# A graph network in four layers: one source column of every fourth chunk of layer 0 summed by one-hot products

## The chip, the core and the metric

The kernel runs on one core of one Trainium2 chip. The metric is the device time of one execution in microseconds (us). The core has five engines that the text speaks of: TensorE (PE in the profile, its weight loads PEld), VectorE (DVE), ScalarE (ACT), GpSimd (POOL) and SyncE (SP). Each runs its own list of instructions in order, and they wait for one another by semaphores.

## What is computed

12500 nodes with 48 features, 200000 edges sorted by their target node. Four layers follow one another; each normalizes the nodes, computes a message for every edge from its source (and target) node, and combines the messages of a node's edges. Layer 0 is the one that most of the change touches:

```python
h = jnp.maximum(_layernorm(x, axis=-1), 0.0)
x = x + _L0_gnn_ref(h, edge_index, edge_attr_32, ...)
# in _L0_gnn_ref
tmp = jnp.concatenate([x[dst], x[src], edge_attr], axis=1)
hid = jax.nn.relu(tmp @ W1 + b1)
msg = hid @ W2 + b2
out = jax.ops.segment_sum(msg, dst, num_segments=12500)
```

Layer 1 is a softmax-weighted sum over a node's edges, layer 2 a maximum, layer 3 a mean of messages from two hidden layers. All is float32.

## The kernel before

The edges are padded to 200704 = 392 chunks of 512 (`NCH` = 392). A chunk is a tile of 128 partitions by 4 columns (`TJ`), so the source rows of one chunk come by four indirect gathers, one per column, each of 128 rows of `table[l]`. POOL issues them (line 609), one after the other, for the whole kernel. The buffers `G` (gathered rows), `K` (input of the first product) and `O` (rows out) hold eight chunks (`RING`); a chunk's place in them is its slot, n mod 8. The nodes, 98 blocks of 128 with the node features, also lie normalized in SBUF as `h`.

Layers 0 and 3 (`MLP`) run as a software pipeline. `pipeline` writes the lists of all chunks out for each engine; a stage with lag k works in step s on chunk s - k. For layer 0:

- POOL, ahead of all: four gathers for chunk n, after the transposes of chunk n - 7 (line 604).
- TensorE, in step s: `transpose_rows(s)` (line 863, four transposes of `G` into `pT`), `layer_1(s-1)` (line 875, one product of 512 columns in two passes), `make_rows(s-3)` (line 894, four products in two passes each, every one with its own weight load from `S`).
- ScalarE: `copy_src` (725), `relu_1` (731), `copy_rows` (764).
- VectorE, in step s: `spread_dst(s)` (line 1079, a scan that spreads the target node's row over its edges), then `scan(s-2)` (line 1091, the running sum of hidden rows into `S`).
- SP: loads of masks, edge features and first rows, two chunks at a time, six chunks ahead; stores of finished rows.

`layer_1(c)` writes one of two PSUM banks, and so it waits until `scan(c-2)` has read that bank (line 872). `layer_1`, `spread_dst` and `scan` form the chain within a chunk; POOL comes back into it by line 604 only.

Layers 1 and 2 (`STREAMED`) already take some columns another way. For a picked column nothing is gathered. The index of each of the 128 edges is split into partition, span of ten blocks, and block within the span. VectorE marks a one-hot tile of ten spans by 128 (line 1108); TensorE multiplies it with the nodes of each span (line 825: ten products of 480 or 490 columns, in two passes, added up in one PSUM bank); VectorE multiplies by the block's one-hot (line 1120) and sums over the ten blocks into `G` (line 1134). In layers 1 and 2 that is done for column 3 of every second chunk, 196 picks. In layer 0 all four columns are gathered.

Ahead of layer 0, POOL writes the nodes' rows to the first edge of each node (`first_rows`, line 570), after the gathers of the first eight chunks and before those of the ninth. At the end of a layer POOL gathers the last rows of the nodes (line 628).

Of the kernel before, what the change touches and what calls it, by code (L numbers as in the profile page):

```python
# [48 lines left out]
PICKS_IN_SET = 2  # L49
ROUND = 1.5 * 2.0 ** 23  # L50
# [3 lines left out]
def picks_before(n):  # L54

    return n // RING * len(PICK_SLOTS) + sum(s < n % RING for s in PICK_SLOTS)

# [14 lines left out]
def pipeline(eng, stages, turns, loop_turns=None):  # L72

    loop_turns = turns if loop_turns is None else loop_turns
    for k in range(RING):
        for lag, stage in stages:
            if k >= lag:
                stage(Chunk(0, k - lag))  # L80
    if loop_turns > 1:
        with eng.Fori(1, loop_turns) as turn:
            for k in range(RING):
                for lag, stage in stages:
                    stage(Chunk(turn, k - lag))
    for turn in range(max(loop_turns, 1), turns):
        for k in range(RING):
            for lag, stage in stages:
                stage(Chunk(turn, k - lag))
    for k in range(max(lag for lag, _ in stages)):  # L90
        for lag, stage in stages:
            if k < lag:
                stage(Chunk(turns, k - lag))
# [11 lines left out]
def build(nc, x_in, src_in, dst_in, dst_prev_in, ea0_in, ea3_in, bound_in, w_in,  # L105
# [14 lines left out]
    STREAM = E // QUADS  # L120
# [7 lines left out]
    NP = picks_before(NCH)  # L128
# [4 lines left out]
    assert B % NODE_BLOCKS == 0 and GROUPS % 2 == 0 and NCH % RING == 0  # L133
    assert SPAN * (D + 1) <= CHUNK and NP * SPAN <= 2 * EC and SETS == HALVES >= 4
    assert (B + 1) % SEARCH_STEP == 0 and NQ <= 2 * STEPS - 2

# [4 lines left out]
    prefix = [dram(f"prefix{l}", (E, row_width[l]), f32) for l in range(4)]  # L141
# [5 lines left out]
    pick_row = dram("pick_row", (NP * P,), f32)  # L147
# [3 lines left out]
    with ctx:  # L151
# [48 lines left out]
        chosen_part = e_halves[:, 0:NP * SPAN].rearrange("p (i s) -> p i s", s=SPAN)  # L200
        pick_i = sb("pick_i", [P, 2, NP], i32)
# [19 lines left out]
        pick_x, pick_s, pick_t = (block_spare[:, i * 2 * NP:(i + 1) * 2 * NP].rearrange("p (a i) -> p a i", a=2)  # L221
# [15 lines left out]
        chosen_rows = [H1[:, i, :] for i in range(2)]  # L237
        S = sb("S", [P, 4, CHUNK])
# [4 lines left out]
        ex = sb("ex", [P, NCH, TJ])  # L243
# [14 lines left out]
        pick_sum = pO + [pH1[1], pH2[1]]  # L258
        pQ = [pO, [pH1[1], pH2[1]]]
# [81 lines left out]
        src_copied = per_layer("src_copied", MLP)  # L341
        sets_marked = per_layer("sets_marked", STREAMED)
# [56 lines left out]
        def _(sp):  # L399
# [25 lines left out]
            for l in range(4):  # L425
# [6 lines left out]
                def load_masks(half, l=l):  # L432

                    if half >= HALVES:
                        return
                    if half >= 2:
                        sp.wait_ge(scanned[l], CH // 2 * (half - 1))
                    cols = CH * QUAD * TJ
                    mrow, rows = (decay_row, mask_f) if l == 1 else (restart_row, mask_h)
                    by_stream = mrow.rearrange("(a e) -> a e", a=QUADS)[:, half * cols:(half + 1) * cols]  # L440
                    sp.dma_start(rows[:, 2 * (half % 2), 0:cols],
                                 by_stream.rearrange("a (o e) -> a o e", o=1).to_broadcast([QUADS, QUAD, cols]))\
                      .then_inc(stream_mask_in[half % 2], 16)
# [12 lines left out]
                def store_half(half, l=l, rows_view=rows_view):  # L456

                    sp.wait_ge(turned_out[l], half + 1)
                    first = half % 2 * CH
                    sp.dma_start(rows_view[half * CH:(half + 1) * CH, :, :].rearrange("c p w -> p c w"),  # L460
                                 O[:, first:first + CH, 0:TJ * WIDE]).then_inc(half_stored[half % 2], 16)
# [29 lines left out]

                def store(c, l=l, rows_view=rows_view):

                    if c.at_pair_start:
                        return
                    sp.wait_ge(rows_copied[l], c.n + 1)
                    W = TJ * D
                    sp.dma_start(rows_view[bass.ds(c.n - 1, 2), :, :].rearrange("c p w -> p c w"),
                                 O[:, c.slot - 1:c.slot + 1, 0:W]).then_inc(rows_stored[c.pair], 16)
# [137 lines left out]
        def _(act):  # L637
# [82 lines left out]
            for l in range(4):  # L720
# [22 lines left out]
                def weight_rows(d, l=l):  # L743

                    for n in (2 * d, 2 * d + 1):
# [7 lines left out]
                    for n in (2 * d, 2 * d + 1):  # L753
# [14 lines left out]
                if l in MLP:  # L768
                    pipeline(act, stages[l], TURNS, 1)
                elif l == 1:  # L770
                    in_steps([(0, weight_rows)], DUOS)
# [17 lines left out]
        def _(pe):  # L789
# [56 lines left out]
            for l in range(4):  # L846
# [50 lines left out]
                stages = {0: [(0, transpose_rows), (1, layer_1), (3, make_rows)],  # L897
                          3: [(0, transpose_rows), (1, layer_1), (3, make_rows), (1, layer_2)]}[l]
                pipeline(pe, stages, TURNS, 1)

        @block.vector
        def _(dve):
# [88 lines left out]
            dve.tensor_scalar(last_edge[:, :], end, -1.0, 0.0, ALU.add, ALU.max).then_inc(places_made, 1)  # L991
            dve.wait_ge(places_made, 2)
            link(dve.tensor_scalar(node_id[:, 0:B], end, -1.0, 0.0, ALU.add, ALU.max))
# [26 lines left out]
            def divided(out, data, by):  # L1020
# [14 lines left out]
                                   pick_x[:, 1, :].rearrange("p (i o) -> p i o", o=1).to_broadcast([P, NP, SPAN]),  # L1035
                                   pick_id[:, 0:SPAN].rearrange("p (o s) -> p o s", o=1).to_broadcast([P, NP, SPAN]),
                                   ALU.is_equal))

# [25 lines left out]
            for l in range(4):  # L1064
# [4 lines left out]
                def spread_dst(c, l=l):  # L1069
# [6 lines left out]
                    if not (c.fixed and c.n < RING):  # L1076
# [4 lines left out]
                       .then_inc(dst_spread[l], 1)  # L1081

# [66 lines left out]
                def turn_in(d, l=l):  # L1149

                    if l == 1:
                        dve.wait_ge(weighted[l], d + 1)
                    else:
                        for n in (2 * d, 2 * d + 1):
                            dve.wait_ge(gathered[n % RING], gathered_by(l, Chunk(0, n)))
                    for i in range(2):
                        last = dve.transpose(by_half(pT[d % 2][:, :], i),  # L1157
                                             by_row(G4[:, (2 * d + i) % RING, :, :].rearrange("p j w -> p (j w)")))
# [17 lines left out]
                def turn_out(d, l=l):  # L1176
# [4 lines left out]
                    for i in range(2):  # L1181
# [23 lines left out]
                stages = {0: [(0, spread_dst), (2, scan)],  # L1205
# [3 lines left out]
                if l in MLP:  # L1209
                    pipeline(dve, stages, TURNS, 1)  # L1210
                else:
                    in_steps(stages, DUOS)

# [141 lines left out]
```

## Time and profile before

| | us |
|---|---|
| median of 3 runs (8382.63 to 8385.63) | 8385.4 |
| the profiled execution | 8385.89 |
| its span | 8384.1 |
| layer 0, first transposes to last transposes | 341.5 to 2263.8 |
| layer 1, about | 2278 to 4120 |
| layer 2, about | 4265 to 6006 |
| layer 3, about | 6250 to 8246 |

| engine | busy us | share of the span |
|---|---|---|
| PE (TensorE, matmuls) | 6560.4 | 78% |
| PEld (TensorE, weight loads) | 3959.1 | 47% |
| DVE (VectorE) | 4648.5 | 55% |
| ACT (ScalarE) | 2054.3 | 25% |
| POOL (GpSimd) | 6242.3 | 74% |

All rows below come from the profiled execution. A share over the span is a mean of stages that differ; what a change in one stage is worth is read from that stage. The clock that is listed with TensorE is the granted one, as a share of 2.4 GHz: 1.00 is 2.4 GHz and 0.50 is 1.2 GHz, and a mean between them is a mixture of the two.

### The profile page before, as it was taken

To read this page: it belongs to the slowest core of one execution; us is meant where nothing else is said; L and a number is where in the kernel's file an instruction comes from. 1 tells how busy PE (TensorE), PEld (TensorE's weight loads), DVE (VectorE), ACT (ScalarE), POOL (GpSimd) and SP (SyncE) were. 2 spreads that over 40 slices of the span, in tenths; PEclk is the share of its full clock that TensorE was granted. 3 is DMA by queue.
4 is the path that set the end of the run, shared out by engine and by line. 5 is a ranking of instruction groups with operands and counts; after the bars stand their busy time and mean duration, and the time that the engine had idled before them with its cause. 6 is when DMAs were issued, how large, how long until landed. Compare 5 with 4: busy or idle time off the path is not lost.

```text
span 8384.1 us, 67529 instructions
## 1 busy us (share of the span) xinstructions
PE 6560.4 (78%) x19688; PEld 3959.1 (47%) x19688; DVE 4648.5 (55%) x6187; ACT 2054.3 (25%) x4698; POOL 6242.3 (74%) x6581
## 2 busy tenths in 40 slices
PE   0388878887769999999579999999308898888883
PEld 0266666666534444444234444444106666666662
DVE  5255555555556666666566666666545555555553
ACT  4133333333212222222220000000004444444441
POOL 6777777777677777777767777777777777777776
PEclk9966676767689999999779999999758888888885
DMA  8344444444423333333222222222214444444442
GB/s 297 78 99 99 99 99 99 99 98 100 84 52 73 73 73 73 73 73 73 60 52 65 65 65 65 65 65 65 52 42 91 93 92 93 93 93 93 92 93 43
DMA packets 1021532, 702.95 MB, mean 84 GB/s; under 512 B 584034, under 2 KB 928788, under 8 KB 1021044
## 3 DMA queue, kind: packets, MB, share of 16 engines
q1 hardware_dynamic: 793216, 481.65, 20.7%
q0 software_dynamic: 211856, 174.76, 14.7%
q10 hardware_dynamic: 16100, 42.23, 1.3%
q8 instruction: 167, 2.74, 0.1%
q14 instruction: 193, 1.58, 0.1%
HBM read 460.25 MB, written 237.79 MB: 83 GB/s over the span
## 4 chain that ended last, share of the span: by engine, by line
POOL 71%; issue 23%; DVE 2%; DMA 2%; PE 1%; ACT 1%; ACTq 0%; SPq 0%; POOLq 0%; DVEq 0%
POOL G L609 64%; POOL R L628 4%; POOL first_rows L570 2%; DMA block_dst<-in_dst_dram,block_idx 1%; DVE S L1172 1%; ACT G L756 1%; DMA G<-table,idx 0%; PE pRows L894 0%; DMA first_rows<-zeros 0%; DVE pT L1157 0%; PE pRows L825 0%; PE pOdd L825 0%; PE pT L863 0%; POOL block_dst L579 0%; PE pOdd L875 0%
## 5 line engine op out<-in xcount | busy, mean ns | idle before, releaser
L609 POOL DMA_INDIRECT G<-table,idx x3136 | 2963.3, 945 | 964.2 <-issue 953.4
L609 POOL DMA_INDIRECT G<-table,e_dst x2748 | 2592.9, 944 | 867.0 <-issue 825.9
L1079 DVE TENSOR_TENSOR_SCAN K<-mask_f,K,pT 48x512 f32<-48x512 bf16 x784 | 1008.1, 1286 | 1992.2 <-PE pT L863 1831.8
L894 PEld LDWEIGHTS pRows<-w,S 128*128 128x128 f32 x6272 | 1600.1, 327 | 522.6 <-issue 471.6
L863 PE MATMUL pT<-ident,G 128*112 128x128 f32 x3136 | 649.3, 344 | 1244.7 <-DMA G<-table,idx 899.4
L894 PE MATMUL pRows<-w,S 128*128 128x48 f32 x6272 | 1456.8, 386 | 0.4 <-DVE S L1091 0.4
L863 PEld LDWEIGHTS pT<-ident,G 128*112 128x112 f32 x3136 | 436.4, 166 | 1598.6 <-DMA G<-table,idx 1158.0
L1157 DVE STREAM_TRANSPOSE pT<-G 128x256 f32<-128x256 f32 x784 | 307.6, 438 | 1247.4 <-DMA G<-table,e_dst 634.9
L825 PE MATMUL pRows<-h,K 128*128 128x490 f32 (+1 forms) x1960 | 816.3, 575 | 92.9 <-DVE h L942 85.6
L825 PE MATMUL pRows<-e_all,K 128*128 128x480 f32 (+1 forms) x1920 | 774.1, 563 | 63.9 <-DVE K L1108 63.9
L756 ACT ACTIVATE G<-G,ex 128x49 f32<-128x49 f32 x1568 | 376.9, 324 | 1341.9 <-issue 1313.7
L725 ACT ACTIVATE K<-pT 48x512 f32<-48x512 f32 x784 | 461.2, 588 | 971.1 <-PE pT L863 946.6
L825 PEld LDWEIGHTS pRows<-h,K 128*128 128x128 f32 x1960 | 375.4, 192 | 520.9 <-issue 419.4
L825 PEld LDWEIGHTS pRows<-e_all,K 128*128 128x128 f32 x1920 | 363.6, 191 | 472.6 <-issue 379.7
L875 PE MATMUL pOdd<-K,w 128*128 128x512 f32 (+1 forms) x784 | 562.9, 810 | 0.0
L875 PE MATMUL pEven<-K,w 128*128 128x512 f32 (+1 forms) x784 | 561.2, 807 | 1.5 <-ACT K L725 1.5
L825 PE MATMUL pOdd<-h,K 128*128 128x490 f32 x980 | 497.5, 590 | 78.1 <-DVE G L1108 78.1
L640 ACT ACTIVATE ns<-ns,eps 128x7 f32<-128x7 f32 x56 | 16.1, 299 | 2146.3 <-DVE ns L935 2120.0
L1172 DVE TENSOR_TENSOR_SCAN S<-mask_f,S,pT 128x256 f32<-128x256 f32 (+1 forms) x784 | 526.4, 711 | 0.0
L825 PE MATMUL pOdd<-e_all,K 128*128 128x480 f32 x960 | 465.9, 567 | 60.2 <-DVE G L1108 60.2
L1091 DVE TENSOR_TENSOR_SCAN S<-mask_f,S,pOdd 128x512 f32<-128x512 bf16 x392 | 501.5, 1279 | 17.7 <-ACT pOdd L741 4.0
L1091 DVE TENSOR_TENSOR_SCAN S<-mask_f,S,pEven 128x512 f32<-128x512 bf16 x392 | 501.3, 1279 | 16.2 <-ACT pEven L741 3.3
(169 smaller groups left out, 6599.1 us busy)
## 6 DMA issues: line engine op xcount, KB each, us to landing
mask_f<-same_row SPq DMA_DIRECT2D x392, 256.0 KB, 3.3
prefix<-O SPq DMA_DIRECT2D x196, 512.0 KB, 5.2
G<-first_rows SPq DMA_DIRECT2D x784, 96.0 KB
prefix<-O SPq DMA_DIRECT2D x392, 192.0 KB
G<-table,idx POOLq DMA_INDIRECT x3136
G<-table,e_dst POOLq DMA_INDIRECT x2748
first_rows<-zeros ACTq DMA_DIRECT2D x14, 2688.0 KB, 11.1
K<-in_ea_dram SPq DMA_DIRECT2D x588, 64.0 KB, 2.6
```

The lines of the kernel that those rows point to most:

```text
L609: pool.indirect_dma_start(rows[:, slot, j, 0:widths[l]], None, table[l], bass.IndirectOffsetOnAxis(ap=at[:, n, j:j + 1], axis=0))\
L628: pool.indirect_dma_start(R[:, q % 2, k, 0:row_width[l]], None, prefix[l], bass.IndirectOffsetOnAxis(ap=ends_at[:, b:b + 1], axis=0))\
L725: act.activation(K[0:D, c.slot, :], pT[c.slot % 2][0:D, :], ACT.Copy).then_inc(src_copied[l], 1)
L756: last = act.activation(g, g, ACT.Copy, scale=ex[:, n, j:j + 1])
L825: last = pe.matmul(pick_sum[i % 4][:, 0:(stop - first) * widths[l]], onehot[i % 4][:, g, :], (h if l == 1 else hq)[:, first:stop, :].rearr ...
L863: last = pe.transpose(o[0:rows_T, :, j], G[:, c.slot, j, 0:rows_T], ident[:, :])
L875: pe.matmul(pH1[c.slot % 2][:, :], w[0:k, :], K[0:k, c.slot, :], start=True, stop=True)\
L894: last = pe.matmul(o, s[:, :, j], (w2_0 if l == 0 else w3_3)[:, :], start=True, stop=True)
L1079: dve.tensor_tensor_scan(K[r, c.slot, :], mask_of(c, r), pT[c.slot % 2][r, :], K[r, (c.slot - 1) % RING, CHUNK - 1:CHUNK], ALU.mult, ALU.add)\
L1091: dve.tensor_tensor_scan(S[:, c.slot % 4, :], mask_of(c, slice(0, P)), data, S[:, (c.slot - 1) % 4, CHUNK - 1:CHUNK], ALU.mult, ALU.add)\
L1157: last = dve.transpose(by_half(pT[d % 2][:, :], i), by_row(G4[:, (2 * d + i) % RING, :, :].rearrange("p j w -> p (j w)")))
L1172: last = dve.tensor_tensor_scan(S_duo[:, d % 2, at], mask, pT[d % 2][:, at], S_duo[:, (d - 1) % 2, at.stop - 1:at.stop], op0, op1)
```

## The change

In layer 0, column 3 of every fourth chunk, from chunk 19 to chunk 387, is no longer gathered: 93 picks (`EDGE_PICKS`; slots 3 and 7, none in the first 16 chunks). The steps of one pick for chunk n are spread over the steps before it:

- SP loads the row of span numbers of the pick into a free part of `mask_f` in its step n - 16 (`load_edge_rows`).
- VectorE marks the one-hot tile in step n - 12 (`mark_edge_pick`, into a part of `H1`, which layer 0 doesn't use).
- TensorE sums in steps n - 11 and n - 10, five of the ten groups in each, behind `make_rows` (`sum_edge_pick`, into a PSUM bank that layer 0 doesn't use).
- VectorE multiplies by the block's one-hot in step n - 9, ahead of `spread_dst` (`choose_edge_pick`), and sums into `G` in step n - 8, behind `spread_dst` (`place_edge_pick`).

All chunks n are 3 mod 4, so place and mark fall into one step of VectorE, n mod 4 = 3, where they stand between `spread_dst` and `scan`.

Beside that all loops end at chunk 390 (`NCH` = 391, the last chunk with an edge in it), in all four layers; `pipeline` becomes `by_chunks`, which writes the same steps out for that many chunks; `last_edge` is clamped to the last row; the arithmetic on picks ahead of layer 0 covers 289 picks instead of 196.

```diff
+EDGE_PICK_SLOTS = (3, 7)
+EDGE_PICK_CYCLE = RING // len(EDGE_PICK_SLOTS)
+EDGE_PICK_FIRST = 2 * RING
+def edge_picks(chunks):
+    return [n for n in range(EDGE_PICK_FIRST, chunks) if n % RING in EDGE_PICK_SLOTS]
+def by_chunks(stages, count):
+    in_steps([(lag, lambda n, stage=stage: stage(Chunk(0, n))) for lag, stage in stages], count)
...
-    NCH = E // CHUNK
-    DUOS = NCH // 2
-    HALVES = NCH // CH
+    NCH = src_in.shape[1]
+    DUOS = -(-NCH // 2)
+    HALVES = GROUPS
...
+        H1_all = H1[:, :, :].rearrange("p a n -> p (a n)")
+        edge_onehot = H1_all[:, 0:PICK_GROUPS * P].rearrange("p (g n) -> p g n", n=P)
+        edge_chosen = H1_all[:, PICK_GROUPS * P:PICK_GROUPS * P + SPAN * D].rearrange("p (b d) -> p b d", d=D)
+        edge_sum = pH2[1]
...
         def gathers_of(l, n):
+            if l == 0 and n in EDGE_PICKS:
+                return [j for j in range(TJ) if j != PICK_COLUMN]
...
+                def load_edge_rows(c, l=l):
+                    starts = [max(0, n - RING - 2 * EDGE_PICK_CYCLE) for n in EDGE_PICKS]
+                    if l != 0 or c.n not in starts:
+                        return
+                    i = starts.index(c.n)
+                    if i == 0:
+                        sp.wait_ge(pick_stored, 16)
+                    if i >= 2:
+                        sp.wait_ge(edges_marked, i - 1)
+                    first = (NP + i) * P
+                    sp.dma_start(mask_f[:, 2 * (i % 2), CHUNK:CHUNK + P],
+                                 pick_row[first:first + P].rearrange("(o n) -> o n", o=1).to_broadcast([P, P]))\
+                      .then_inc(edge_row_in[i % 2], 16)
...
-                    pipeline(sp, [(RING, store), (0, load)], TURNS, 1)
+                    by_chunks([(RING, store), (0, load), (0, load_edge_rows)], NCH)
...
+                def sum_edge_pick(c, l=l):
+                    steps = EDGE_PICK_CYCLE - 2
+                    for i, n in enumerate(EDGE_PICKS):
+                        k = c.n - (n - RING - EDGE_PICK_CYCLE) - 1
+                        if not 0 <= k < steps:
+                            continue
+                        if k == 0:
+                            pe.wait_ge(edges_marked, i + 1)
+                            pe.wait_ge(h_made[0], NQ)
+                        for g in range(PICK_GROUPS * k // steps, PICK_GROUPS * (k + 1) // steps):
+                            first, stop = g * SPAN, min((g + 1) * SPAN, B)
+                            last = pe.matmul(edge_sum[:, 0:(stop - first) * D], edge_onehot[:, g, :],
+                                             h[:, first:stop, 0:D],
+                                             start=g == 0, stop=g == PICK_GROUPS - 1)
+                        if k == steps - 1:
+                            last.then_inc(edges_summed, 1)
-                stages = {0: [(0, transpose_rows), (1, layer_1), (3, make_rows)],
+                stages = {0: [(0, transpose_rows), (1, layer_1), (3, make_rows), (0, sum_edge_pick)],
...
-            dve.tensor_scalar(last_edge[:, :], end, -1.0, 0.0, ALU.add, ALU.max).then_inc(places_made, 1)
+            dve.wait_ge(places_made, 1)
+            link(dve.tensor_scalar(node_id[:, 0:B], end, -1.0, 0.0, ALU.add, ALU.max))
+            link(dve.tensor_scalar(node_id[:, 0:B], node_id[:, 0:B], float(NCH * CHUNK - 1), None, ALU.min))
+            dve.tensor_copy(last_edge[:, :], node_id[:, 0:B]).then_inc(places_made, 1)
...
+                def choose_edge_pick(c, l=l):
+                    if c.n + RING + 1 not in EDGE_PICKS:
+                        return
+                    i = EDGE_PICKS.index(c.n + RING + 1)
+                    dve.wait_ge(edges_summed, i + 1)
+                    dve.tensor_tensor(edge_chosen, edge_sum[:, 0:SPAN * D].rearrange("p (b d) -> p b d", d=D),
+                                      chosen_part[:, NP + i, :].rearrange("p (b o) -> p b o", o=1)
+                                      .to_broadcast([P, SPAN, D]), ALU.mult)
+                def place_edge_pick(c, l=l):
+                    if c.n + RING not in EDGE_PICKS:
+                        return
+                    dve.wait_ge(scanned[l], c.n - 2)
+                    dve.tensor_reduce(G[:, c.slot, PICK_COLUMN, 0:D], edge_chosen.rearrange("p b d -> p d b"), AX, ALU.add)
+                def mark_edge_pick(c, l=l):
+                    if c.n + RING + EDGE_PICK_CYCLE not in EDGE_PICKS:
+                        return
+                    i = EDGE_PICKS.index(c.n + RING + EDGE_PICK_CYCLE)
+                    dve.wait_ge(edge_row_in[i % 2], (i // 2 + 1) * 16)
+                    row = mask_f[:, 2 * (i % 2), CHUNK:CHUNK + P]
+                    dve.tensor_tensor(edge_onehot, row.rearrange("p (o n) -> p o n", o=1).to_broadcast([P, PICK_GROUPS, P]),
+                                      span_id.rearrange("p (g o) -> p g o", o=1).to_broadcast([P, PICK_GROUPS, P]),
+                                      ALU.is_equal).then_inc(edges_marked, 1)
...
-                stages = {0: [(0, spread_dst), (2, scan)],
+                stages = {0: [(0, choose_edge_pick), (0, spread_dst), (0, place_edge_pick), (0, mark_edge_pick), (2, scan)],
```

## Rows read from the trace of the kernel before

**Rows 1.** The page: its chain that ended last, and its costliest group.
```profile
POOL 71%; issue 23%; DVE 2%; DMA 2%; PE 1%; ACT 1%; ACTq 0%; SPq 0%; POOLq 0%; DVEq 0%
POOL G L609 64%; POOL R L628 4%; POOL first_rows L570 2%; DMA block_dst<-in_dst_dram,block_idx 1%; DVE S L1172 1%; ACT G L756 1%; DMA G<-table,idx 0%; PE pRows L894 0%; DMA first_rows<-zeros 0%; DVE pT L1157 0%; PE pRows L825 0%; PE pOdd L825 0%; PE pT L863 0%; POOL block_dst L579 0%; PE pOdd L875 0%
...
L609 POOL DMA_INDIRECT G<-table,idx x3136 | 2963.3, 945 | 964.2 <-issue 953.4
```
**Rows 2.** Stretches (columns in the first line): one of layers 0, 1 and 2 each.
```profile
core 0: us, PE busy (x) PEld busy (x) DVE busy (x) ACT busy (x) POOL busy (x), PEclk, DMA share, GB/s
...
400.00:800.00 400.00, 323.46 (x1119) 246.88 (x1118) 205.01 (x160) 126.34 (x240) 302.15 (x322) 0.67 0.47 99
...
2800.00:3500.00 700.00, 661.08 (x1600) 306.00 (x1599) 446.31 (x720) 153.90 (x640) 529.14 (x561) 0.98 0.33 73
...
4300.00:5000.00 700.00, 656.10 (x1635) 309.18 (x1634) 441.85 (x714) 0.00 (x0) 529.05 (x561) 1.00 0.28 64
```
**Rows 3.** POOL's timeline (start, length, what): first and last of 15 gathers.
```profile
2241.71 0.94 POOL L609 DMA_INDIRECT G<-table,idx  x1 [0.30 <-issue]
...
2259.18 0.94 POOL L609 DMA_INDIRECT G<-table,idx  x1 [0.30 <-issue]
```
**Rows 4.** TensorE's timeline: transposes of chunk 16 and of chunk 391.
```profile
389.44 0.65 PE L863 MATMUL pT<-ident,G 128*112 128x128 f32 x4 [0.46 <-DMA G<-table,idx]
...
2263.80 1.10 PE L863 MATMUL pT<-ident,G 128*112 128x128 f32 x4 [2.46 <-DMA G<-table,idx]
```
**Rows 5.** Timeline of layer 0's start: chunk 8, then chunks 10 to 12.
```profile
364.60 0.61 PE L863 MATMUL pT<-ident,G 128*112 128x128 f32 x4
...
370.42 0.60 PEld L863 LDWEIGHTS pT<-ident,G 128*112 128x112 f32 x4
...
370.99 0.30 PEld L875 LDWEIGHTS pOdd<-K,w 128*128 128x128 f32 x2
371.10 1.02 PE L875 MATMUL pOdd<-K,w 128*128 128x512 f32 x2
...
371.53 2.14 PEld L894 LDWEIGHTS pRows<-w,S 128*128 128x128 f32 x8 [0.24 <-issue]
...
375.61 1.28 DVE L1091 TENSOR_TENSOR_SCAN S<-mask_f,S,pOdd 128x512 f32<-128x512 bf16 x1
376.48 0.60 PEld L863 LDWEIGHTS pT<-ident,G 128*112 128x112 f32 x4
...
376.71 0.61 PE L863 MATMUL pT<-ident,G 128*112 128x128 f32 x4
...
377.05 0.30 PEld L875 LDWEIGHTS pOdd<-K,w 128*128 128x128 f32 x2
...
377.41 1.29 DVE L1079 TENSOR_TENSOR_SCAN K<-mask_f,K,pT 48x512 f32<-48x512 bf16 x1 [0.53 <-PE pT L863]
```
**Rows 6.** TensorE's timeline in layer 2: sums of two picks, and gaps before them.
```profile
5330.64 16.05 PE L825 MATMUL pRows<-e_all,K 128*128 128x480 f32 x40 [1.54 <-DVE K L1108]
...
5383.65 1.07 PE L825 MATMUL pOdd<-e_all,K 128*128 128x480 f32 x2 [2.03 <-DVE G L1108]
5384.56 0.97 PE L825 MATMUL pOdd<-e_all,G 128*128 128x480 f32 x2
...
5506.41 17.52 PE L825 MATMUL pRows<-e_all,K 128*128 128x480 f32 x40 [2.55 <-DVE K L1108]
```
**Rows 7.** Groups by line and shape, 4300 to 6000 us (layer 2): VectorE's pick operations.
```profile
L1108 DVE TENSOR_TENSOR K<-mask_f,pEven 128x1280 f32<-128x1280 f32 x141 | 204.5, 1477 | 0.0
...
L1134 DVE TENSOR_REDUCE G<-H 128x48 f32<-128x480 f32 x192 | 171.6, 932 | 0.0
...
L1120 DVE TENSOR_TENSOR H<-pRows,e_halves 128x480 f32<-128x480 f32 x96 | 57.4, 639 | 1.4 <-PE pRows L825 1.4
```
**Rows 8.** TensorE's timeline in layer 0: `layer_1` before and after a gap.
```profile
414.48 1.02 PE L875 MATMUL pEven<-K,w 128*128 128x512 f32 x2
...
419.97 1.00 PE L863 MATMUL pT<-ident,G 128*112 128x128 f32 x4 [2.80 <-DMA G<-table,idx]
420.77 1.91 PE L875 MATMUL pOdd<-K,w 128*128 128x512 f32 x2
```
**Rows 9.** Timeline: VectorE's first operation of layer 0, and one load issued by SP.
```profile
342.75 2.68 DVE L1079 TENSOR_TENSOR_SCAN K<-mask_f,K,pT 48x512 f32<-48x512 bf16 x2 [124.96 <-DMA mask_f<-same_row]
...
389.14 0.42 SPq L488 DMA_DIRECT2D mask_f<-same_row  x1
```

More of the change, by code:

```diff
@@ L69, in __init__ @@
         self.fixed = isinstance(self.n, int)
[L72 to L93, printed above, removed]
+def by_chunks(stages, count):
+    in_steps([(lag, lambda n, stage=stage: stage(Chunk(0, n))) for lag, stage in stages], count)
 def in_steps(stages, count):
@@ L132, in build, with chunks_of, columns_of @@
     ZERO_STEP = next(k for k in (7, 6, 5, 3, 2, 1) if EC // 16 % k == 0)
-    assert B % NODE_BLOCKS == 0 and GROUPS % 2 == 0 and NCH % RING == 0
-    assert SPAN * (D + 1) <= CHUNK and NP * SPAN <= 2 * EC and SETS == HALVES >= 4
+    assert B % NODE_BLOCKS == 0 and GROUPS % 2 == 0 and DUOS == 2 * HALVES
+    assert SPAN * (D + 1) <= CHUNK and NP_ALL * SPAN <= 2 * EC and SETS == HALVES >= 4
     assert (B + 1) % SEARCH_STEP == 0 and NQ <= 2 * STEPS - 2
+    def chunks_of(d):
+        return range(2 * d, min(2 * d + 2, NCH))
+    def columns_of(d):
+        return len(chunks_of(d)) * CHUNK
     dram = lambda name, shape, dt: nc.dram_tensor(name, shape, dt, kind="Internal").ap()
@@ L140, in build @@
     table = [dram(f"table{l}", (N, widths[l]), f32) for l in range(4)]
-    prefix = [dram(f"prefix{l}", (E, row_width[l]), f32) for l in range(4)]
+    prefix = [dram(f"prefix{l}", (NCH * CHUNK, row_width[l]), f32) for l in range(4)]
     first_rows = dram("first_rows", (E + N, D), f32)
@@ L341, in build @@
         src_copied = per_layer("src_copied", MLP)
+        edges_marked = sem("edges_marked")
+        edges_summed = sem("edges_summed")
+        edge_row_in = [sem(f"edge_row_in{i}") for i in range(2)]
         sets_marked = per_layer("sets_marked", STREAMED)
@@ L439, in load_masks @@
                     mrow, rows = (decay_row, mask_f) if l == 1 else (restart_row, mask_h)
-                    by_stream = mrow.rearrange("(a e) -> a e", a=QUADS)[:, half * cols:(half + 1) * cols]
-                    sp.dma_start(rows[:, 2 * (half % 2), 0:cols],
-                                 by_stream.rearrange("a (o e) -> a o e", o=1).to_broadcast([QUADS, QUAD, cols]))\
+                    by_stream = mrow[0:QUADS * STREAM].rearrange("(a e) -> a e", a=QUADS)
+                    first, stop = half * cols, min((half + 1) * cols, STREAM)
+                    sp.dma_start(rows[:, 2 * (half % 2), 0:stop - first],
+                                 by_stream[:, first:stop].rearrange("a (o e) -> a o e", o=1)
+                                 .to_broadcast([QUADS, QUAD, stop - first]))\
                       .then_inc(stream_mask_in[half % 2], 16)
@@ L458, in store_half @@
                     sp.wait_ge(turned_out[l], half + 1)
-                    first = half % 2 * CH
-                    sp.dma_start(rows_view[half * CH:(half + 1) * CH, :, :].rearrange("c p w -> p c w"),
-                                 O[:, first:first + CH, 0:TJ * WIDE]).then_inc(half_stored[half % 2], 16)
+                    first, chunks = half % 2 * CH, range(half * CH, min((half + 1) * CH, NCH))
+                    sp.dma_start(rows_view[chunks.start:chunks.stop, :, :].rearrange("c p w -> p c w"),
+                                 O[:, first:first + len(chunks), 0:TJ * WIDE]).then_inc(half_stored[half % 2], 16)
                 def load(c, l=l):
@@ L743, in weight_rows @@
                 def weight_rows(d, l=l):
-                    for n in (2 * d, 2 * d + 1):
+                    for n in chunks_of(d):
                         act.wait_ge(gathered[n % RING], gathered_by(l, Chunk(0, n)))
@@ L752, in weight_rows @@
                         act.wait_ge(scanned[l], d // 2 * 2 - 2)
-                    for n in (2 * d, 2 * d + 1):
+                    for n in chunks_of(d):
                         for j in range(TJ):
@@ L768, in _ @@
                 if l in MLP:
-                    pipeline(act, stages[l], TURNS, 1)
+                    by_chunks(stages[l], NCH)
                 elif l == 1:
@@ L1153, in turn_in @@
                     else:
-                        for n in (2 * d, 2 * d + 1):
+                        for n in chunks_of(d):
                             dve.wait_ge(gathered[n % RING], gathered_by(l, Chunk(0, n)))
-                    for i in range(2):
+                    for i in range(len(chunks_of(d))):
                         last = dve.transpose(by_half(pT[d % 2][:, :], i),
@@ L1180, in turn_out @@
                         dve.wait_ge(half_stored[d // 2 % 2], ((l - 1) * TURNS + d // 4) * 16)
-                    for i in range(2):
+                    for i in range(len(chunks_of(d))):
                         last = dve.transpose(by_row(O[:, (2 * d + i) % RING, 0:W4]), by_half(S_duo[:, d % 2, 0:CHUNK], i))
@@ L1209, in _ @@
                 if l in MLP:
-                    pipeline(dve, stages, TURNS, 1)
+                    by_chunks(stages, NCH)
                 else:
```

42 lines of the change are left out of this document (24 added, 18 removed).

## The prediction

> **What bounds the kernel now.** I read the page first for the engine that the end hangs on, then the kernel stage by stage, then single steps of layer 0. On the page the chain that ended last is POOL's for 71% of the span, and 64% is the line that issues the gathers; its idle time is all "issue", so nothing holds it up [rows 1]. The table of stretches says where there is room: in layer 0 the matmul engine is busy for 323 of 400 us, at a granted clock of 0.67, so it works mostly at the lower of its two levels, 1.2 GHz; in layers 1 and 2 it is busy for some 94% at about 1.0 (2.4 GHz); VectorE is idle for a third to a half of each [rows 2]. POOL's timeline gives the pace of layer 0: between 2241.71 and 2259.18 lie 14 gathers, all evenly spaced, so one takes 17.47 / 14 = 1.248 us, a chunk of four 4.99, and four chunks 20.0 us [rows 3]. It agrees with the stage as a whole: from the transposes of chunk 16 (389.44) to those of chunk 391 (2263.80) it is 4.998 us a chunk [rows 4].
>
> So a gather less is worth 1.25 us, as long as POOL still sets the pace. The question is whether it does when TensorE takes the work over.
>
> **What is removed.** In layer 0, 93 picks (chunks 19 to 387, every fourth) take one gather each away, and chunk 391 four: 97. In layers 1 and 2 chunk 391 drops three gathers each (its fourth was a pick already), in layer 3 four. Those ten stand on POOL's path at the ends of POOL-paced layers: 10 x 1.248 = 12.5 us. With POOL alone, four chunks of layer 0 would take 15 x 1.248 = 18.7 us.
>
> **What TensorE needs for a step.** At the start of layer 0 eight chunks lie ready, and TensorE runs without waiting for gathers: the weight loads of the transposes start at 370.42 and, two chunks on, at 376.48, so a chunk takes 3.03 us at full clock, again and again from chunk 5 to chunk 15 [rows 5]. The weight loads alone fill that: 0.60 + 0.30 + 2.14 = 3.04. Four chunks: 12.1 us.
>
> **What a pick adds to TensorE.** `sum_edge_pick` issues ten groups, each of two passes, 18 of them with 480 columns and two with 384. In layer 2 two such picks run as 40 matmuls in 16.05 us at full clock [rows 6], so one takes 8.0 us, in two halves of 4.0 behind the `make_rows` of two consecutive steps. 12.1 + 8.0 = 20.1 us for four chunks: more than POOL's 18.7, and as much as the 20.0 of before. So TensorE becomes the bound, and the 121 us (97 x 1.248) that POOL saves in layer 0 are gone before any wait is counted.
>
> Here a rule of the Trainium skill speaks for the change ("Perfetto Trace Analysis", Identifying the Most-Contended Engine): TensorE's matmul busy share is not to be taken for its load, and LDWEIGHTS busy share is one of the two measures to use instead. By it layer 0's loads are busy for 247 of 400 us, room is left, and POOL would go on setting the pace; that result is a rival below. For the plain steps the trace agrees with the rule; in the pick stream it doesn't: loads are busy for 309 of 700 us there, matmuls for 656 [rows 2].
>
> **The wait that VectorE adds.** The list of layer 0 now runs, in the step of chunk m with m mod 4 = 3: `spread_dst(m)`, `place_edge_pick`, `mark_edge_pick`, and only then `scan(m-2)`. TensorE's next `layer_1(m)` waits for that scan (its bank is still being read). There is no slack: in the burst the scan ended at 375.61 + 1.28 = 376.89 and the weight load of the next `layer_1` began at 377.05 [rows 5]. Place is a reduction of 128x480 (0.93 us), mark a comparison of 128x1280 (1.48) [rows 7]; 2.41, less 0.1 for that gap, makes the scan 2.3 us late, and TensorE, in order, stands: behind `layer_1(m)` are queued `make_rows`, the first half of the sum and the next transposes, and with these POOL, which waits for transposes seven chunks back. The half sum follows only behind this wait and can't fill it. `choose_edge_pick` (0.64 [rows 7]) comes before `spread_dst` where m mod 4 = 2; it starts when the sum ends, while TensorE transposes (0.61, and 0.09 to the spread [rows 5]), so it costs nothing; without that cover it would be 0.6 x 93 = 56 us.
>
> 12.1 + 8.0 + 2.3 = 22.4 us for four chunks.
>
> **The clock after that wait.** Before the wait lie `make_rows` and transposes, weight loads mostly. In layer 0 as it is, a gap of 2.80 us after a step at full clock (`layer_1` 1.02 us) is followed by one at the lower level (1.91) [rows 8]. In layer 2 a gap of 2.55 us made the 40 matmuls behind it take 17.52 instead of 16.05 us, 1.5 more [rows 6]. Another, of 2.03 us, is followed by matmuls at full clock. No row shows a gap in this mixture, so its cost has bounds: nothing, and `layer_1` and a whole half sum at the lower level, 0.9 + 4.0 = 4.9 us. I take the two nearest rows together, since here a `layer_1` and a sum stand behind the gap: 0.9 for the one [rows 8], 1.5 for the other [rows 6], 2.4 in all.
>
> 22.4 + 2.4 = 24.8 us.
>
> **Work that hides.** The prologue's pick arithmetic grows from 196 to 289 columns, and two small operations come in ahead of `last_edge`; VectorE idles 124.96 us before layer 0 [rows 9], so nothing. SP gets 93 loads of one row for all partitions, about 0.42 us of issue each [rows 9], and waits ahead of them for a mark made a cycle earlier; behind it queue the store of a finished pair and the loads of one due six chunks (over 30 us) later. The four loops of layers 0 and 3 were unrolled already.
>
> **The sum.** Chunk 8's transposes start at 364.60 [rows 5], unchanged, since the first half sum stands behind them. Then come 93 cycles (chunks 8 to 379) and ten plain chunks at 3.03 that POOL has gathered ahead: transposes of chunk 390 at 364.6 + 93 C + 30.3. What follows the last transposes stays. Against 2263.80 the difference is 93 C - 1868.9 us; for C = 24.8 it is +437.5. With -12.5 from the other layers +425. The profiled execution took 8385.9 us (span 8384.1, 1.8 around it; the median is 0.5 less, no difference): 8811 us.
>
> **The rivals.**
> - *VectorE's order costs nothing*, as if the marks ran in its idle time: C = 20.1, layer 0 unchanged, 8385.9 + 0.4 - 12.5 = 8374. For it: VectorE is idle half of layer 0. Against: that idle time lies behind the scan, and the wait of `layer_1` is on this scan.
> - *POOL goes on setting the pace*: -121 - 12.5 = -133.5, 8252, the faster side. It decides at a plain step of (18.7 - 8.0) / 4 = 2.68 us or less with no wait; weight loads that slip under the sums' matmuls could give it. For it: layer 0's loads are busy for 247 of 400 us only [rows 2]. Against: the burst's 3.03, with the loads one behind the other [rows 5]. It is the result that the rule of the Trainium skill above would give.
> - *The lower clock lasts* through the half sum: C up to 27.3, +670 - 12.5, 9043. For it: layer 0's mean of 0.67 between the levels 0.5 and 1.0 is two thirds of its time there [rows 2]. Against: sums without gaps run at full clock, and the burst of plain steps does.
> - That the change doesn't do what it says would be picks that still gather: I see the column taken out of the list in `gathers_of`, and give it nothing.
>
> **How the numbers follow.** The forecast has 0.80. Its own range runs from C = 22.4 (the clock holds; 8588) to 26.4 (a loss of 4.0: `layer_1` and three quarters of a half sum; 8960); 0.3 us a cycle for the sizes of the steps lowers the one end to 8560. I give 8560 to 8960. Marks for nothing 0.07, POOL 0.05, lasting low clock 0.08 stay outside, 0.20 together. 0.2% is 16.8 us, about what a measurement of this kernel can tell from no change. 8374 is within it. So faster 0.06 (POOL, and a little of the marks), same 0.06, slower 0.88.
>
> **What would show it.** Right: in layer 0 POOL waits for transposes instead of issue; TensorE is busy for 85 to 95% at a clock near 0.9; four chunks take 24 to 26 us; before every fourth `layer_1` stands a gap of about 2.3 us released by VectorE's scan, behind place and mark. Wrong: no such gap (first rival), gathers of layer 0 evenly 1.248 us apart over whole cycles (second), a clock under 0.8 (third). Layers 1 to 3 should each be 3.7 to 5 us shorter and otherwise alike.

## The result: 8810 us, and the profile after

| | before | after |
|---|---|---|
| median us (8 runs each) | 8383.5 | 8809.6 |
| profiled execution us | 8385.89 | 8808.77 |
| its span us | 8384.1 | 8806.9 |

The ratio is 1.0508 with a 95% interval of 1.0497 to 1.052: the change makes the kernel 5.1% slower. The forecast was 8811 us, in a range of 8560 to 8960.

The page of the changed kernel: POOL's share of the chain that ended last, and its costliest group (columns as in [rows 1]).

```profile
POOL 50%; issue 16%; DVE 2%; ACT 1%; DMA 0%; PE 0%; POOLq 0%; DVEq 0%
...
L633 POOL DMA_INDIRECT G<-table,idx x3035 | 2869.7, 946 | 1489.8 <-issue 870.4
```

POOL's share fell from 71% to 50%. Of the gathers from `table,idx` (layers 0 and 3) 101 are gone (3136 to 3035), but their line sat idle for 1489.8 us instead of 964.2, and only 870.4 of it is issue. The waits of the changed kernel between 400 and 2600 us, layer 0, say for whom (waited, for whom: us in total, times, longest):

```profile
POOL G L633 <- PE pT L887: 589.0, 175, 5.8
...
POOL G L633 <- issue: 353.7, 1157, 0.4
...
PE pOdd L899 <- DVE S L1166: 168.1, 88, 1.9
```

POOL now stands for TensorE's transposes (line 887), and TensorE, once in every cycle of four chunks, for VectorE's scan (line 1166) before `layer_1` (line 899): 168.1 us in 88 waits, 1.9 us each. TensorE waits for no gather in this stretch. The stretch of layer 0 that answers to the first of [rows 2]:

```profile
core 0: us, PE busy (x) PEld busy (x) DVE busy (x) ACT busy (x) POOL busy (x), PEclk, DMA share, GB/s
400.00:800.00 400.00, 368.86 (x1218) 244.74 (x1217) 212.59 (x176) 101.26 (x192) 233.18 (x248) 0.86 0.38 82
```

TensorE is busy for 92% at a mean clock of 0.86 (81% and 0.67 before). Its loads are busy for 245 us, no more than before, though it is now the engine that POOL waits for. One cycle in the timeline of the changed kernel, TensorE and VectorE (start, length):

```profile
1510.54 0.97 DVE L1145 TENSOR_REDUCE G<-H 128x48 f32<-128x480 f32 x1
1511.53 1.49 DVE L1154 TENSOR_TENSOR H<-mask_f,pEven 128x1280 f32<-128x1280 f32 x1
...
1511.82 0.61 PE L887 MATMUL pT<-ident,G 128*112 128x128 f32 x4
...
1512.93 1.27 DVE L1166 TENSOR_TENSOR_SCAN S<-mask_f,S,pOdd 128x512 f32<-128x512 bf16 x1
...
1514.35 1.85 PE L899 MATMUL pOdd<-K,w 128*128 128x512 f32 x2 [1.92 <-DVE S L1166]
...
1516.00 1.90 PE L918 MATMUL pRows<-w,S 128*128 128x48 f32 x8
...
1517.69 6.09 PE L934 MATMUL pOdd<-h,H 128*128 128x480 f32 x10
...
1523.62 0.60 PE L887 MATMUL pT<-ident,G 128*112 128x128 f32 x4
...
1526.59 4.10 PE L934 MATMUL pOdd<-h,H 128*128 128x480 f32 x10
...
1530.54 0.60 PE L887 MATMUL pT<-ident,G 128*112 128x128 f32 x4
...
1533.50 0.61 PE L887 MATMUL pT<-ident,G 128*112 128x128 f32 x4
...
1536.75 0.61 PE L887 MATMUL pT<-ident,G 128*112 128x128 f32 x4
```

Place (line 1145) and mark (1154) run ahead of the scan; the scan ends at 1514.20, and TensorE, through with its transposes at 1512.43, begins `layer_1` at 1514.35. Then `layer_1` takes 1.85 us, where it took 1.02 in [rows 5], and the first half of the sum (line 934) 6.09, where the second half takes 4.10. The granted clock of this cycle, piece by piece (columns as above), shows when it falls:

```profile
1512.40:1514.30 1.90, 0.04 (x1) 0.00 (x0) 1.87 (x3) 0.59 (x1) 1.29 (x3) 1.00 0.09 14
1514.30:1517.70 3.40, 3.35 (x11) 2.34 (x11) 2.50 (x2) 0.66 (x1) 2.50 (x3) 0.54 0.77 159
1517.70:1521.40 3.70, 3.70 (x6) 1.80 (x7) 0.00 (x0) 0.33 (x1) 1.88 (x2) 0.50 0.64 168
1521.40:1536.70 15.30, 15.27 (x58) 10.61 (x57) 8.29 (x8) 4.42 (x8) 7.85 (x9) 1.00 0.25 52
```

In the gap it is still 1.00; it falls while `layer_1` runs, stands at 0.50 through `make_rows` and the first part of the half sum, and is back at 1.00 from 1521.4 on, for the rest of the cycle.

From one 887 to the same one of the next cycle it is 1536.75 - 1511.82 = 24.9 us. All 93 cycles together, from the transposes of chunk 8 to those of chunk 380, and then to chunk 390:

```profile
367.25 0.61 PE L887 MATMUL pT<-ident,G 128*112 128x128 f32 x4
...
2679.32 0.61 PE L887 MATMUL pT<-ident,G 128*112 128x128 f32 x4
...
2710.26 0.61 PE L887 MATMUL pT<-ident,G 128*112 128x128 f32 x4
```

(2679.32 - 367.25) / 93 = 24.86 us. The four steps of a cycle take 11.73, 6.91, 2.97 and 3.26 us on the average (the first two carry the halves of the sum). Chunk 8 starts 2.65 us later than in [rows 5]. Where the 423 us of the span went is read from the first gather of last rows of each layer (line 652; 628 before):

```profile
2723.03 0.94 POOL L652 DMA_INDIRECT R<-prefix,last_edge  x1 [25.65 <-DMA prefix<-O]
...
4578.49 0.94 POOL L652 DMA_INDIRECT R<-prefix,last_row  x1 [9.99 <-DMA prefix<-O]
...
6448.33 0.94 POOL L652 DMA_INDIRECT R<-prefix,last_row  x1 [9.88 <-DMA prefix<-O]
...
8672.14 0.94 POOL L652 DMA_INDIRECT R<-prefix,last_edge  x1 [16.20 <-DMA prefix<-O]
```

And in the kernel before:

```profile
2277.69 0.94 POOL L628 DMA_INDIRECT R<-prefix,last_edge  x1 [17.57 <-DMA prefix<-O]
...
4138.88 0.94 POOL L628 DMA_INDIRECT R<-prefix,last_row  x1 [12.02 <-DMA prefix<-O]
...
6014.62 0.94 POOL L628 DMA_INDIRECT R<-prefix,last_row  x1 [10.06 <-DMA prefix<-O]
...
8249.09 0.94 POOL L628 DMA_INDIRECT R<-prefix,last_edge  x1 [22.51 <-DMA prefix<-O]
```

So layer 0 ends 445.3 us later, and layers 1, 2 and 3 give 5.7, 5.9 and 10.7 us back.

### The profile page after: what moved, and what is told of

It reads as the page before. It is cut to its first block, busy times and chain, and to the rows that moved or that the text cites. A ratio compares the mean times of both kernels' runs of the same rounds, so it can differ in the third digit from the quotient of the medians.

```text
span 8806.9 us, 71515 instructions
## 1 busy us (share of the span) xinstructions
PE 7178.9 (82%) x21518; PEld 4224.5 (48%) x21518; DVE 4926.5 (56%) x6460; ACT 2050.2 (23%) x4687; POOL 6141.3 (70%) x6474
## 4 chain that ended last, share of the span: by engine, by line
POOL 50%; issue 16%; DVE 2%; ACT 1%; DMA 0%; PE 0%; POOLq 0%; DVEq 0%
POOL G L633 45%; POOL R L652 4%; POOL first_rows L594 1%; DVE S L1247 1%; ACT G L780 1%; DVE pT L1232 0%; PE pRows L918 0%; DVE G L1209 0%; DMA prefix<-O 0%; DMA R<-prefix,last_row 0%; DVE G L1183 0%; DVE K L1183 0%; DVE O L1257 0%; DMA G<-table,e_dst 0%; DVE H L1195 0%
## 5 line engine op out<-in xcount | busy, mean ns | idle before, releaser
L633 POOL DMA_INDIRECT G<-table,idx x3035 | 2869.7, 946 | 1489.8 <-issue 870.4
L887 PE MATMUL pT<-ident,G 128*112 128x128 f32 x3128 | 527.2, 295 | 879.4 <-DMA G<-table,idx 532.8
L887 PEld LDWEIGHTS pT<-ident,G 128*112 128x112 f32 x3128 | 413.5, 155 | 1267.6 <-DMA G<-table,idx 750.9
L934 PE MATMUL pOdd<-h,H 128*128 128x480 f32 x1860 | 953.1, 668 | 0.0
L899 PE MATMUL pOdd<-K,w 128*128 128x512 f32 (+1 forms) x780 | 501.7, 731 | 177.3 <-DVE S L1166 177.3
L934 PEld LDWEIGHTS pOdd<-h,H 128*128 128x128 f32 x1860 | 414.6, 233 | 419.8 <-issue 419.8
## 6 DMA issues: line engine op xcount, KB each, us to landing
first_rows<-zeros ACTq DMA_DIRECT2D x14, 2688.0 KB, 10.7
```

Of the source, the lines that this page charges most:

```text
L633: pool.indirect_dma_start(rows[:, slot, j, 0:widths[l]], None, table[l], bass.IndirectOffsetOnAxis(ap=at[:, n, j:j + 1], axis=0))\
L887: last = pe.transpose(o[0:rows_T, :, j], G[:, c.slot, j, 0:rows_T], ident[:, :])
L899: pe.matmul(pH1[c.slot % 2][:, :], w[0:k, :], K[0:k, c.slot, :], start=True, stop=True)\
L934: last = pe.matmul(edge_sum[:, 0:(stop - first) * D], edge_onehot[:, g, :], h[:, first:stop, 0:D], start=g == 0, stop=g == PICK_GROUPS - 1)
```

## The experiments

Each kernel is the changed kernel with the edits named there. Ratios are to the kernel before, in runs on the same chip.

### 1. The scan ahead of place and mark

```diff
-(0, choose_edge_pick), (0, spread_dst), (0, place_edge_pick), (0, mark_edge_pick), (2, scan)
+(0, choose_edge_pick), (0, spread_dst), (2, scan), (0, place_edge_pick), (0, mark_edge_pick)
```

> Only the order of VectorE's list in layer 0 changes: the scan stands ahead of place and mark. The changed kernel takes 24.86 us for four chunks of layer 0, of which TensorE stands 1.9 us before every fourth layer_1. Theory (the late scan is a wait of TensorE, and the wait also costs the clock): both go, four chunks take the plain 12.1 and the sum's 8.0, 20.1 to 20.4 us, so 93 x (20.3 - 24.86) = -424: 8385 us (8365 to 8410), and no gap stands before layer_1. Rival 1 (the clock falls because the steps are weight loads mostly, with or without the wait): only the 1.9 go, 93 x 1.9 = 177: 8633. Rival 2 (the wait only moves, the half sum then waits for the late mark): near 8810.

Measured: 8378.3 us, ratio 0.9992 (0.9983 to 1.0001). A stretch of layer 0, and the same place in the cycle:

```profile
1200.00:1600.00 400.00, 399.30 (x1506) 282.76 (x1505) 259.50 (x218) 124.84 (x236) 279.82 (x297) 1.00 0.45 101
```

```profile
1517.72 1.28 DVE L1166 TENSOR_TENSOR_SCAN S<-mask_f,S,pOdd 128x512 f32<-128x512 bf16 x1
1518.92 0.95 DVE L1145 TENSOR_REDUCE G<-H 128x48 f32<-128x480 f32 x1
1519.01 0.61 PE L887 MATMUL pT<-ident,G 128*112 128x128 f32 x4
1519.46 1.02 PE L899 MATMUL pOdd<-K,w 128*128 128x512 f32 x2
1519.79 1.48 DVE L1154 TENSOR_TENSOR H<-mask_f,pEven 128x1280 f32<-128x1280 f32 x1
...
1521.99 4.26 PE L934 MATMUL pOdd<-h,H 128*128 128x480 f32 x10
```

TensorE doesn't stand any more, the clock is 1.00, `layer_1` takes 1.02 and the half sum 4.26 us. A cycle takes 20.22 us. The whole loss of 431 us hung on the place of two VectorE operations in one list; without it TensorE's own work, 99.8% busy, brings layer 0 back to within 12.4 us of before (the first gather of last rows stands at 2290.04 instead of 2277.69), and the shorter layers 1 to 3 more than make up for these. Both rivals of this run are out. Here too the loads are busy for only 283 of 400 us.

### 2. Work in the gap

```diff
+def fill(c):
+    if c.n + RING + EDGE_PICK_CYCLE - 1 in EDGE_PICKS:
+        for _ in range(2):
+            pe.matmul(edge_sum[:, 0:SPAN * D], ident[:, :], h[:, 0:SPAN, 0:D], start=True, stop=True)
-(0, transpose_rows), (1, layer_1), (3, make_rows), (0, sum_edge_pick)
+(0, transpose_rows), (0, fill), (1, layer_1), (3, make_rows), (0, sum_edge_pick)
```

> The changed kernel with two more products of 480 columns (0.8 us each at full clock), whose result nobody reads, between the transposes and the layer_1 that waits for the late scan; the wait itself stays. Theory (the idle gap, not the mixture of work, lets the clock fall): the gap shrinks to about 0.3 us, layer_1 behind it runs in 1.02 instead of 1.85 us and the first half sum in 4.1 instead of 6.1, though more work is done: 93 x 2.7 = 251 less, 8559 us (8540 to 8650). Rival (the clock doesn't hang on this gap): no change where the products fit into the gap, 8810, or up to 93 x 1.6 = 149 more, 8959, where they don't.

Measured: 8574.9 us, ratio 1.0227 (1.0212 to 1.0243). One cycle of it (line 944 is the added work):

```profile
1505.96 1.77 PE L944 MATMUL pOdd<-h,ident 128*128 128x480 f32 x4
1506.61 1.27 DVE L1172 TENSOR_TENSOR_SCAN S<-mask_f,S,pOdd 128x512 f32<-128x512 bf16 x1
...
1508.03 1.10 PE L899 MATMUL pOdd<-K,w 128*128 128x512 f32 x2 [0.29 <-DVE S L1172]
...
1510.63 4.26 PE L934 MATMUL pOdd<-h,H 128*128 128x480 f32 x10
```

More work, and 235 us less time than the changed kernel. The scan is as late as there; only TensorE idles for 0.29 us instead of 1.92 while it waits, and the granted clock of this cycle is 1.00. A cycle takes 22.35 us. Experiment 1 has neither the gap nor the added work, and the same full clock, so it is the gap and not the mixture of work that lets the clock fall. That splits the loss of a cycle: 22.35 - 20.22 = 2.1 us are the wait, and 24.86 - 22.35 = 2.5 us the clock that falls behind it.

### 3. The ends alone

```diff
-return [n for n in range(EDGE_PICK_FIRST, chunks) if n % RING in EDGE_PICK_SLOTS]
+return []
```

> The changed kernel with an empty list of picks in layer 0: all that is left of the change are the loops that end at chunk 390 and the clamp. Theory: 14 gathers less at 1.248 us on POOL's path, 17.5 us: 8366 us. Rival 1 (the ends save more than the gathers, since stores and scans of the last chunk go too; layers 1 to 3 of the changed kernel are 22.5 us shorter instead of 12.5): 8356. Rival 2 (the ends hide behind other work): 8384.

Measured: 8357.9 us, ratio 0.9968 (0.9956 to 0.998), 26.8 us less than before, not 17.5. In its profiled execution the first gather of last rows of layer 0 waits 14.50 us for the store of the layer's rows, where it waited 17.57 before, and that of layer 3 18.80 instead of 22.51:

```profile
2269.02 0.94 POOL L652 DMA_INDIRECT R<-prefix,last_edge  x1 [14.50 <-DMA prefix<-O]
...
8220.80 0.94 POOL L652 DMA_INDIRECT R<-prefix,last_edge  x1 [18.80 <-DMA prefix<-O]
```

So 6.8 us of the surplus lie in the ends of the two layers, behind the last gather. The first rival is right. This run is also the measure of the picks themselves: experiment 1, with every fourth chunk picked in the right order, is 20.4 us slower than the same kernel without picks in layer 0. What it has against the kernel before, 6.4 us and inside its interval, comes from the ends and not from the picks.

### 4. Two of ten groups in each sum

```diff
-for g in range(PICK_GROUPS * k // steps, PICK_GROUPS * (k + 1) // steps):
+for g in range(k, k + 1):
-start=g == 0, stop=g == PICK_GROUPS - 1)
+start=g == 0, stop=g == steps - 1)
```

with the order of experiment 1.

> The scan ahead of place and mark, and of the ten groups of each pick's sum only two are multiplied (the output of layer 0 is then not the reference's): gathers, marks, choices and loads stay, TensorE's part of a pick falls from 8.0 to 1.6 us. Theory (TensorE's sums are what keeps POOL from setting the pace): four chunks need 12.1 + 1.6 = 13.7 us of TensorE, less than POOL's 15 x 1.248 = 18.7, so POOL paces again: layer 0 97 gathers shorter than before, 8384 - 121 - 12.5 = 8250 us (8235 to 8265), POOL waiting for issue only. Rival (something else of the picks bounds, VectorE's list or SP's loads): at or above 8370.

Measured: 8242.8 us, ratio 0.9831 (0.9816 to 0.9846), 142 us less than before, where 134 were expected (the ends' surplus of experiment 3 is in it). POOL's gathers between 400 and 2000 us (line, count, busy, mean, idle before and what ended it):

```profile
L633 POOL DMA_INDIRECT G<-table,idx x1283 | 1210.6, 944 | 391.0 <-issue 381.6 <-PE pT L887 9.5
```

POOL is back at its own pace. All that the picks need beside the matmuls fits; the sums' matmuls are what TensorE has no room for.

### 5. Choose behind the scan as well

```diff
-(0, choose_edge_pick), (0, spread_dst), (0, place_edge_pick), (0, mark_edge_pick), (2, scan)
+(0, spread_dst), (2, scan), (0, choose_edge_pick), (0, place_edge_pick), (0, mark_edge_pick)
```

Place then waits for one scan more (`c.n - 1`).

> Choose, place and mark all stand behind the scan in VectorE's list; still every fourth chunk. With the scan first, but choose ahead of spread_dst, four chunks took 20.22 us and one of the plain steps (n mod 4 = 3) 3.25 instead of 3.0. Theory (choose ahead of spread_dst delays the next scan by a quarter of a microsecond, so it isn't covered as forecast): that step falls to 3.0, 93 x 0.25 = 23 less: 8355 us. Rival (choose is covered, the 3.25 come from elsewhere): 8378.

Measured: 8377.2 us, ratio 0.9991 (0.9982 to 1.0001): no change against experiment 1. The step with n mod 4 = 3 did shrink, from 3.25 to 3.08 us, but the one after it grew from 7.08 to 7.26, and the cycle stayed at 20.21. The forecast of this run missed. The traces show where the 0.2 us went: in experiment 1 `choose_edge_pick` (1512.98 to 1513.64) holds up `spread_dst` and with it a scan that ends at 1516.25, and the weight load of the next `layer_1` starts at 1516.37; here `choose_edge_pick` (1516.63 to 1517.26) holds up the `spread_dst` of the next step, whose scan ends at 1519.87, and the load starts at 1519.99. So the delay moved on by one step and was not removed.

### 6. Only the mark behind the scan

```diff
-(0, choose_edge_pick), (0, spread_dst), (0, place_edge_pick), (0, mark_edge_pick), (2, scan)
+(0, choose_edge_pick), (0, spread_dst), (0, place_edge_pick), (2, scan), (0, mark_edge_pick)
```

> Of the changed kernel's order only the mark moves behind the scan, place stays ahead of it, so the scan is late by 0.97 instead of 2.46 us and TensorE's gap should be about 0.4 instead of 1.9 us. Theory (a long gap lets the clock fall, a short one doesn't): clock 1.00, four chunks 20.2 + 0.4 = 20.65: 8378 + 40 = 8418 us. Rival (any gap that comes again in each cycle lets it fall): 2.2 to 2.8 us a cycle more, 8620 to 8680.

Measured: 8488.7 us, ratio 1.0122 (1.0107 to 1.0138), between the two. The gap is 0.5 us in each cycle:

```profile
1503.48 1.10 PE L899 MATMUL pOdd<-K,w 128*128 128x512 f32 x2 [0.51 <-DVE S L1166]
```

In 76 of 93 cycles the first step then takes 7.1 to 7.8 us, at most 0.8 more than in experiment 1; in 17 it takes 9.5 to 10.4. The granted clock is 1.00 over a first step of 7.8 us (from 1502.4 on) and 0.67 over one of 10.4 (from 1202.0 on): in the long ones the clock falls. In the changed kernel 92 of 93 first steps take over 10.4 us, where experiment 2 needs 9.22. So a gap of 1.9 us costs the clock nearly always, one of 0.5 us now and then: neither answer that was set up beforehand.

### 7. A pick in every eighth chunk

```diff
-EDGE_PICK_SLOTS = (3, 7)
+EDGE_PICK_SLOTS = (7,)
```

> The changed kernel's order, the scan last, but only every eighth chunk takes a pick (46 of them), whose sum is then spread over six steps. Theory (what matters is whether TensorE has room): eight chunks need 8 x 3.03 + 8.0 + 1.9 = 34.1 us of TensorE at full clock against POOL's 31 x 1.248 = 38.7; POOL paces, the wait and what the clock loses fit into the room, 46 gathers less than with the ends alone: 8358 - 57 = 8301 us (8295 to 8330). Rival (with room the clock stays low, 4.2 us a plain step and 16 a sum make 50 us for eight chunks): 8358 + 46 x 10 = 8800 or above.

Measured: 8301.2 us, ratio 0.9901 (0.9886 to 0.9917).

```profile
1200.00:1600.00 400.00, 363.18 (x1351) 263.36 (x1350) 243.53 (x198) 129.80 (x246) 302.50 (x321) 0.91 0.49 104
```

The waits between 400 and 2150 us:

```profile
PE pT L887 <- DMA G<-table,idx: 113.5, 95, 2.9
...
PE pOdd L899 <- DVE S L1166: 21.5, 16, 1.9
```

TensorE still stands for the late scan in 16 of the 45 cycles, and the clock is only 0.91, but it also waits for gathers again, and POOL is busy for 302.5 of 400 us, its own pace ([rows 2]: 302.15). With room on TensorE the same order costs nothing that can be seen: 46 gathers at 1.248 us less than experiment 3 would be 8300.5 us.

### 8. A pick in every fifth chunk, all behind the scan

```diff
-EDGE_PICK_CYCLE = RING // len(EDGE_PICK_SLOTS)
+EDGE_PICK_CYCLE = 5
-return [n for n in range(EDGE_PICK_FIRST, chunks) if n % RING in EDGE_PICK_SLOTS]
+return list(range(EDGE_PICK_FIRST, chunks, EDGE_PICK_CYCLE))
```

with the order of experiment 5.

> Every fifth chunk from 16 takes a pick (75 of them), choose, place and mark behind the scan, the sum spread over three steps. Theory (the better rate is where TensorE just keeps below POOL): five chunks need 5 x 3.0 + 8.0 = 23.0 us of TensorE at full clock against POOL's 19 x 1.248 = 23.7; POOL paces: 8358 - 75 x 1.248 = 8264 us (8260 to 8300). Rival (as soon as TensorE waits for POOL the clock falls and TensorE bounds): near the ends alone, 8340 to 8380.

Measured: 8263.7 us, ratio 0.9856 (0.9841 to 0.9871): 1.4% faster than before, and faster than both kernels of this case.

```profile
1200.00:1600.00 400.00, 396.16 (x1526) 288.03 (x1525) 266.38 (x221) 134.15 (x254) 302.35 (x321) 0.99 0.50 107
...
L633 POOL DMA_INDIRECT G<-table,idx x321 | 302.9, 944 | 97.8 <-issue 95.1 <-PE pT L887 2.7
```

POOL keeps its pace, and TensorE is busy for 99%: the two are about balanced here. Against experiment 3 the 75 picks save 94.2 us, 1.256 us each.

## Why the prediction was right, point by point

**POOL stops setting the pace.** Right: 12.1 + 8.0 = 20.1 us were forecast for TensorE's own work on four chunks, and experiment 1 has 20.22 at clock 1.00. Experiment 4 shows it from the other side: with a fifth of the sums' matmuls POOL paces, and the 8252 us that the second rival gave come about (8243). That rival needed room on TensorE, put as a plain step of 2.68 us or less; experiments 7 and 8 make the room by fewer picks, and in both POOL paces.

**The rule on load shares.** The Trainium skill ("Perfetto Trace Analysis", Identifying the Most-Contended Engine) names two measures of TensorE's headroom in place of the matmul busy share: the share of the peak arithmetic that is done (MFU), and the LDWEIGHTS busy share. The second is the one that the prediction looked at, and here the measurement decides against it: loads are busy for 283 of 400 us in experiment 1, while POOL waits for TensorE and matmuls are busy for 399. That there was no room is shown by experiment 4, not by either share.

**The wait behind place and mark.** The mechanism is the one forecast: scan late, `layer_1` behind it, everything else behind `layer_1`. The size was 2.3 us; the gap in the trace is 1.92, and the cost between experiments 1 and 2 is 2.1 a cycle.

**The cover of choose.** `choose_edge_pick` was forecast to cost nothing. This missed by a little: the step behind it takes 3.25 us where the same step of the burst takes 3.07, since the scan that it pushes back is the one that the next `layer_1` waits for (experiment 5). That is 0.2 us a cycle, 17 us in all, and it is part of the 20.22.

**The clock behind the wait.** Forecast at 2.4 us between bounds of 0 and 4.9; measured 2.5 (experiments 1 and 2), of which 0.8 lie in `layer_1` in the cycle shown, as 0.9 did in the forecast. That the two nearest rows, added, hit the mean is partly luck: in 92 of 93 cycles the first step lies between 10.5 and 13.0 us, against 9.22 in experiment 2, so single cycles lose from 1.2 to 3.8 us.

**The cycle.** 24.8 forecast, 24.86 measured; 93 cycles make 5.7 us of the difference.

**Work that hides.** This step missed: layer 0's chunk 8 starts 2.65 us later, where nothing was forecast. The rows' scatter on POOL starts 2.1 us later than before (205.94 instead of 203.79), so the delay lies ahead of it. There one of POOL's gathers is long, before and after:

```profile
181.05 2.12 POOL L609 DMA_INDIRECT G<-table,idx  x1 [0.30 <-issue]
...
182.41 4.15 POOL L633 DMA_INDIRECT G<-table,idx  x1 [0.30 <-issue]
```

The difference, 2.0 us, is nearly all of the delay. In both kernels this gather ends 0.12 us after the same operation of VectorE (lines 1040 and 1087, ends at 183.05 and 186.44). That operation comes later now: the pick arithmetic ahead of it has 289 columns instead of 196, and its last large operation alone takes 3.17 us instead of 2.25. In experiment 3, with 196 columns, the scatter starts at 203.51 and chunk 8 at 363.86, so the delay belongs to the picks. The prediction looked only at VectorE's own idle time ahead of layer 0. That POOL's gather waits for VectorE there is read from these ends; no run tests it by itself.

**The ends.** Ten gathers at 1.248, 12.5 us, were forecast for layers 1 to 3; they gave 22.3. The term was mis-sized: it counted gathers only. The waits behind the last gathers shrank too, in layers 1 to 3 by 2.0, 0.2 and 6.3 us (the rows of lines 628 and 652), which is 8.5 of the 9.8 us that the term lacked; experiment 3 shows the same in layers 0 and 3, 6.8 us together. In layer 0 the last transposes to the first gather of last rows shrank from 13.89 to 12.77 us.

**The sum.** Forecast +425, measured +423 in the profiled executions: 2.65 (start) + 443.8 (chunk 8 to the last transposes; forecast 437.5) - 1.1 - 22.3 = 423. The excess of the first two, 9, and the excess of the ends, 11, cancel. That part of the agreement is chance.

**The rivals.** The first, VectorE's order costing nothing, is out for this kernel, and is the result of experiment 1: 8374 forecast, 8378 measured. The third, a clock that stays low, is out on the average: 0.86, and 6.91 us, full clock, for the step with the second half of the sum. Single cycles come near it: in 27 of 93 the first step takes 12.9 to 13.0 us.

## What to carry to other kernels

When work moves from the engine that sets the pace to one that idles, take the receiving engine's time per step from a stretch where it runs unhindered, add the new work there, and compare the sum with the pace: the break-even share of moved work comes out of that before anything is built. Here one pick in n chunks leaves POOL 4.99 n - 1.25 us and TensorE 3.03 n + 8.0, equal at n = 4.7: at n = 4 the picks lose 20 us even in the right order (experiments 1 and 3), at n = 5 they save 94. In a list that another engine waits on, put new operations behind the one that is waited for; here two operations of VectorE, 2.5 us together, cost 431 us over 93 rounds in the wrong place, and behind the scan the cycle is TensorE's own work. If TensorE must stand, look for a second price, the clock behind the gap: here 2.5 us behind a gap of 1.9 us, and work of no use in the gap made the kernel 235 us faster.

## What was not expected of the hardware

A gap of only 0.5 us between transposes and `layer_1` is followed by a slow first step in 17 of 93 cycles (experiment 6). In layers 0 and 3 one chunk less shortens the wait between the last gather and the first gather of last rows by 3.1 and 3.7 us (experiment 3), beside the gathers themselves; in layer 3 this wait is 16.16 to 19.44 us in the profiled executions with the shorter loops, and 22.51 before. And in the prologue a gather of POOL takes 2.12 us before and 4.15 in the changed kernel, instead of 0.94, and ends 0.12 us behind an operation of VectorE.
